# Two attention phases and two sorted expert phases on one core: where block steps enter, how the block lists are computed, and what of the second token phase is issued early

## The edit

It has three parts.

1. `ENTERS` names only `slot` in both token phases. All block steps stand behind the last group's `slot`; none stands among its stages.
2. The steps of the lists are placed one by one (`plan_steps`, `program`): the early list at seven steps per group behind group 23, its moved part at eight per group, the rest list at two steps per block. A step waits for the one before it when it is reached itself. The rest list of `gnn0` is made of two segments per expert, so that the first blocks cover tokens of the first 24 groups. `MOVE_AT` goes from 24 to 32, `FILL_FROM` from 26 to 34; the moved part of the rest list (`row_at` and the packing) goes to 27.5 slots behind the end.
3. `AHEAD` puts the first steps of `gnn1`'s groups 0 to 2 among the blocks 114 to 134 of `exp0`, on all four compute engines. SyncE loads the adjacency and the tokens of the first groups (three and four loads of 256 KB) ahead of the row load 118. Blocks from 122 on use few banks again. Row and block buffers of `exp0` and `exp1` are separated from what `gnn1` needs.

```diff
-MOVE_AT, FILL_FROM = 24, 26
-ENTERS = {
-    "gnn0": ("ln3_weigh", "gate_stats", "gate_apply", "gate_turn", "hid0", "hid3", "logits", "logit_turn", "number", "onehot"),
-    "gnn1": ("rden_turn", "mix", "linear", "gate_stats", "gate_pow", "gate_apply", "gate_copy", "logits", "logit_turn",
-             "index", "onehot"),
+MOVE_AT, FILL_FROM, NEXT_FROM = 32, 34, 118
+MOVED = ("row_at", "b_code", "pack2", "pack4", "words")
+AHEAD = {
+    "POOL": (("mask", 0, 114), ("mask", 1, 115), ("mask_self", 0, 116), ("ln0_pow", 0, 118), ("ln0_pow", 1, 121),
+             ("mask_self", 1, 123)),
+    "DVE": (("ln0_stats", 0, 115), ("ln0_aggr", 0, 115), ("ln0_prep", 0, 115), ("ln0_shift", 0, 119), ("ln0_stats", 1, 120),
+            ("ln0_aggr", 1, 120), ("ln0_prep", 1, 120), ("ln0_shift", 1, 124), ("ln0_stats", 2, 127), ("ln0_aggr", 2, 127),
+            ("ln0_prep", 2, 127)),
+    "ACT": (("ln0_apply", 0, 122), ("xn_copy", 0, 126), ("q_copy", 0, 129), ("k_copy", 0, 130), ("ln0_apply", 1, 130),
+            ("xn_copy", 1, 133), ("v_copy", 0, 134)),
+    "PE": (("xn_turn", 0, 124), ("q", 0, 127), ("k", 0, 128), ("xn_turn", 1, 132), ("v", 0, 133)),
 }
+ENTERS = {"gnn0": ("slot",), "gnn1": ("slot",)}
...
     if engine == "DVE":
-        items.append((slot("rank_base", SEEN[phase] - 1) + 0.5, 3, 0, ("early", 0, 0)))
-        items.append((slot("rank_base", groups - 5) + 0.5, 3, 1, ("early", 1, 1)))
-        items += [(end + len(enters) + 0.5 + 12 * k, 3, k, ("rest", k, k)) for k in range(2)]
...
+        for which in ("early", "rest"):
+            steps = plan_steps(phase, which)
+            for k, step in enumerate(steps):
+                moved = step in MOVED
+                k -= steps.index("row_at") if moved else 0
+                if which == "rest":
+                    at = end + len(enters) + (26.5 if moved else 0.5) + k / 2
+                elif moved:
+                    at = slot("rank_base", groups - 5) + 0.5 + k * STEP[phase] / 8
+                else:
+                    at = slot("rank_base", SEEN[phase] - 1) + 0.25 + (k * STEP[phase] / 7 if k > 1 else k / 4)
+                free.append((at, 3, k, (which, step, step)))
...
+                few = b < MANY_FROM or phase == "exp0" and b >= NEXT_FROM + 4
...
+            def first_loads_of_gnn1():
+                p = phases["gnn1"]
+                seen = 4 * SEEN["gnn0"] + CLASSES["gnn0"] - 1
+                for b in range(seen - OUT_BUFS, seen):
+                    wait_out(sp, "exp0", b)
+                for g in range(ADJ_BUFS):
+                    load_adj(p, g)
+                for g in range(X_BUFS):
+                    load_x(p, g)
...
+                    if (phase, b) == ("exp0", NEXT_FROM):
+                        first_loads_of_gnn1()
...
-                def make(name, ins):
-                    planned[0] += 1
-                    assert planned[0] == plan_at(gate, which, name)
-                    ins.then_inc(plan_dve, 1)
-                    dve.wait_ge(plan_dve, planned[0])
...
+                if planned[0]:
+                    dve.wait_ge(plan_dve, planned[0])
+                planned[0] += 1
+                assert planned[0] == plan_at(gate, which, step)
...
+                elif step == "row_at":
+                    dve.wait_ge(plan_moved, plan_moves(gate, which, 2))
```

More of the change, by code:

```diff
@@ L160, in order, with plan_steps @@
     return first + [(stage, g) for _, _, g, stage in stand if (stage, g) not in first]
+def plan_steps(gate, which):
+    n = CLASSES[gate]
+    first, pairs = which == "early", gate == "gnn1"
+    width = n if first or pairs else 2 * n
+    sums = ("sum_in",) + tuple(f"sum{k}" for k in range((width - 1).bit_length()))
+    if first:
+        head = ("cnt_i", "cnt_s", "nblk") if pairs else ("cnt_i", "mid_i", "cnt_s", "nblk", "mid_s", "mid_lo", "mid_hi")
+    else:
+        head = ("cnt_i", "fill_at", "cleared", "cnt_s", "full", "nblk")
+    place = ("from", "offset", "pick", "starts") + (() if first else ("beyond",)) + ("start_at", "codes", "code_at")
+    used = ("used_to", "used_from", "used") if first else ()
+    return head + sums + ("begins", "past", "begun", "at") + place + used + tuple(
+        step for step in MOVED if step != "pack4" or PER_WORD["exp" + gate[-1]] == 8)
@@ L185, in program @@
-    fixed = [item for _, _, _, item in items if item[0] == "stage"]
-    free = sorted(item for item in items if item[3][0] != "stage")
-    merged, at_of = [], {item[3]: item[0] for item in items}
+        return enters[max(k, 0)] if k < len(enters) else end + k
+    ahead = AHEAD.get(engine, ())
+    taken = {(stage, g) for stage, g, _ in ahead} if phase == "gnn1" else set()
+    fixed = [("stage", stage, g) for stage, g in order(phase, engine, groups) if (stage, g) not in taken]
+    free = [(block_slot(b), 1 if engine == "PE" else 2, b, ("block", b, b)) for b in range(-4, n)]
@@ L188, in program @@
+    free.sort()
+    merged = []
     for item in fixed:
-        while free and free[0][0] < at_of[item]:
+        while free and free[0][0] < slot(*item[1:]):
             merged.append(free.pop(0)[3])
@@ L501, in build @@
         LISTS = [(gate, which) for gate in GNN for which in ("early", "rest")]
-        def steps_of(gate, which):
-            scan = ("sum_in",) + tuple(f"sum{k}" for k in range((CLASSES[gate] - 1).bit_length()))
-            some = ("begins", "used_to", "used_from", "used") if which == "early" else ("begins", "begun", "kept", "both")
-            head = () if which == "early" else ("fill_at", "cleared")
-            return ("cnt_i",) + head + ("cnt_s", "full") + (("nblk",) if which == "rest" else ()) + scan + ("step_of", "past", "started") \
-                + some + ("starts", "start_at", "codes", "code_at") + ("row_at", "b_code", "pack2") \
-                + (("pack4",) if gate == "gnn0" else ()) + ("words",)
         def plan_at(gate, which, step):
             at = LISTS.index((gate, which))
-            return sum(len(steps_of(*one)) for one in LISTS[:at]) + steps_of(gate, which).index(step) + 1
+            return sum(len(plan_steps(*one)) for one in LISTS[:at]) + plan_steps(gate, which).index(step) + 1
         def plan_moves(gate, which, n):
@@ L774, in _ @@
                             put_block(phase, g)
+                        continue
+                    if kind == "ahead":
+                        step(phases["gnn1"], stage, g)
                         continue
@@ L1032, in _ @@
                         block_step(g)
+                    elif kind == "ahead":
+                        step(phases["gnn1"], stage, g)
                     else:
@@ L1145, in block_step @@
                     if b == 0:
-                        phases[GATE_OF[phase]].wait(act, "scores", groups - 1)
+                        phases[GATE_OF[phase]].wait(act, "scores" if two else "linear2", groups - 1)
                     if two and b == 0:
@@ L1180, in _ @@
                     else:
-                        step(phases[name], stage, g)
+                        step(phases["gnn1" if kind == "ahead" else name], stage, g)
         @block.vector
@@ L1514, in make_z @@
                 def make_z(b):
[L1515 removed]
+                    row = row_in[phase][b % ROW_BUFS]
                     wait_row(dve, phase, b)
```

226 lines of the change are left out of this document (129 added, 97 removed).

## The computation

```python
x = x + _L0_gnn_ref(_layernorm(x), adj, ...)   # one-head attention, two linear layers with swish and layer norms
x = x + _L0_ffn_ref(_layernorm(x), ...)        # H = gelu(xf @ W1 + b1); one of 8 experts by argmax of softmax(H @ Wg + bg)
x = x + _L1_gnn_ref(_layernorm(x), adj, ...)   # four-head attention, output projection, relu
x = x + _L1_ffn_ref(_layernorm(x), ...)        # top 2 of 8 experts, each gelu(xf @ w1 + b1) @ w2 + b2, weighted
```

## Where the time went without the edit

| | before |
|---|---|
| runs, us | 1545.94, 1546.34, 1551.78 |
| profiled execution, us | 1557.39 |
| its span, us | 1555.6 |
| TensorE (PE) busy, us (share) | 1406.2 (90%) |
| VectorE (DVE) busy | 1269.0 (82%) |
| ScalarE (ACT) busy | 1258.6 (81%) |
| GpSimd (POOL) busy | 957.4 (62%) |
| mean granted TensorE clock | 0.967 |

### One profiled run, no edit

How to read it: one execution, slowest core, us unless ns; L and a number is a source line. 1 busy time by engine, 2 the same in 40 slices (tenths; PEclk the granted TensorE clock), 3 DMA queues, 4 the chain that set the end, 5 groups by cost and what they waited for, 6 DMA issues and landing times. The chain is left out here.

```text
span 1555.6 us, 49255 instructions
## 1 busy us (share of the span) xinstructions
PE 1406.2 (90%) x12758; PEld 1156.2 (74%) x12790; DVE 1269.0 (82%) x5942; ACT 1258.6 (81%) x4010; POOL 957.4 (62%) x1024
## 2 busy tenths in 40 slices
PE   5899999999998799999959999999988779999997
PEld 4667676776665799999936666666656669999997
DVE  5999999999985566555438999999998768888886
ACT  2899999999996456555559999999988658998986
POOL 2468888788775555454444777777765445555544
PEclk8999999999998899999979999999999889999999
DMA  5643665253101232222221222222201114322221
GB/s 163 170 123 86 210 161 135 82 136 97 55 23 47 55 85 74 70 70 64 75 82 46 63 66 77 64 66 64 66 26 42 36 53 104 88 67 68 62 63 29
DMA packets 161354, 124.96 MB, mean 80 GB/s; under 512 B 19033, under 2 KB 145802, under 8 KB 160062
## 3 DMA queue, kind: packets, MB, share of 16 engines
q1 hardware_dynamic: 141844, 78.90, 18.7%
q0 software_dynamic: 18624, 42.65, 9.6%
q10 hardware_dynamic: 618, 0.27, 0.1%
HBM read 76.55 MB, written 55.81 MB: 85 GB/s over the span
## 5 line engine op out<-in xcount | busy, mean ns | idle before, releaser
L1160 ACT ACTIVATE scored<-bank,cols 128x128 f32<-128x128 f32 x776 | 221.3, 368 | 119.3 <-PE bank L994 83.8
L754 POOL DMA_INDIRECT sorted_gnn<-y_out,slot x256 | 259.8, 1015 | 78.8 <-issue 66.1
L759 POOL DMA_INDIRECT out<-yb,x_in x155 | 156.2, 1008 | 160.2 <-issue 100.3
L1007 PE MATMUL bank<-w_down,scored 128*128 x1552 | 213.6, 281 | 10.1 <-ACT scored L1160 5.3
L731 POOL TENSOR_TENSOR rstd_ln<-ve_ln,half_neg 128x4 f32<-128x4 f32 x160 | 172.1, 1083 | 73.2 <-DVE ve_ln L1254 72.0
L759 POOL DMA_INDIRECT x<-yb,x_in x135 | 132.0, 978 | 137.6 <-issue 70.5
L1007 PEld LDWEIGHTS bank<-w_down,scored 128*128 128x128 f32 x1552 | 193.6, 195 | 16.2 <-issue 14.8
L1080 ACT ACTIVATE prob<-bank,far 128x128 f32<-128x128 f32 x512 | 188.6, 438 | 5.7 <-DVE far L1380 5.7
L1529 DVE SCALAR_TENSOR_TENSOR x_in<-down_b,x_in 128x128 f32<-128x128 f32 x445 | 155.9, 350 | 6.2 <-issue 2.5
L1160 ACT ACTIVATE qT<-bank,cols 128x128 f32<-128x128 f32 x384 | 109.7, 369 | 52.9 <-PE bank L994 47.9
L994 PE MATMUL bank<-xnT,f_w 128*128 128x128 f32 x1080 | 145.4, 278 | 0.2 <-ACT scored L1160 0.2
(11 more groups left out here) (248 smaller groups left out, 3834.7 us busy)
## 6 DMA issues: line engine op xcount, KB each, us to landing
x_in<-sorted_gnn SPq DMA_DIRECT2D x290, 66.5 KB
adj_in<-in_adj SPq DMA_DIRECT2D x64, 256.0 KB
x_in<-in_x SPq DMA_DIRECT2D x32, 256.0 KB
x_plus<-lnf_b SPq DMA_DIRECT2D x8, 1024.0 KB
x_plus<-in_x POOLq DMA_DIRECT2D x8, 1024.0 KB
x_res<-x_plus SPq DMA_DIRECT2D x32, 256.0 KB, 4.1
sorted_gnn<-y_out,slot POOLq DMA_INDIRECT x256
x_in<-x SPq DMA_DIRECT2D x16, 256.0 KB
```

The lines of the kernel that those rows point to most:

```text
L754: pool.indirect_dma_start(sorted_rows[name], bass.IndirectOffsetOnAxis(slot[g % 2][:, t:t + 1], 0), y[:, t, :], None).then_inc(scattered[g ...
L759: pool.indirect_dma_start({"exp0": x2, "exp1": out_rows}[phase], bass.IndirectOffsetOnAxis(row_in[b % ROW_BUFS][:, TOKEN:TOKEN + 1].bitcas ...
L1007: last = pe.matmul(to, hb[b % 3][:, k * each + c, :], row_of(w_down[phase], e * each + c), start=c == 0, stop=c == each - 1)
L1160: last = act.activation(hb[b % 3][:, c, :], bank[place["up", b][0]][:, c * P:(c + 1) * P], ACT.Gelu, bias=cols[:, bass.ds(at, 1)] if two e ...
```

## A guess before measuring

Expert blocks were taken as bound by TensorE's products, with time to be had only where block and group paces break. Terms 2 + 2 + 5.5 + 7 - 6.7 - 6.7 + 8 = 11.1 us gave a 1535.2 us median, range 1520 to 1552.

## Measured

New time over old: 0.9942, so faster.

Seven runs of the changed kernel gave a median of 1541.50 us (1536.72 to 1543.66), seven of the kernel before, on the same chip, 1549.55 us. The ratio is 0.9942, with a 95% interval of 0.9921 to 0.9964: 8 to 9 us faster. The forecast was 11.1 us (1535.2 from 1546.34, a ratio of 0.9928), and 1541.5 lies in its range of 1520 to 1552. The profiled execution took 1543.66 us.

The account below looks back on a forecast made before the run.

Parts of the forecast that it names:

- What bounds it: Mid-`exp0` blocks cost their TensorE products, 1.9 us each; time is to be had only where block or group pace breaks.
- Early lists (+4): `gnn0` and `gnn1`: spreading the early list's burst of steps gains 2.0 us in each, bounds 0 and 3.7 each.
- Blocks out of the last group (+5.5, +7): Ends of `gnn0` and `gnn1`: the last group's chain alone reaches `slot` sooner; gains 5.5 (2 to 8) and 7 us (2 to 10).
- The transport too late (-6.7, twice): `exp0` and `exp1`: VectorE waits 5.9 us at `row_at` for the rest list's transfer; loses 6.7 us each, bounds 3 and 8.5.
- The head (+8): First `gnn1` steps within `exp0`: 17.3 us gained before `prob`, 9.3 paid in blocks, net 8.0 us, bounds 3 and 13.
- The sum: All terms together: 11.1 us gained, 1546.3 us for the profiled execution and 1535.2 us for the median.
- No wait at `row_at`: Rival, expert phases: the list is there in time and both transport losses go, 1521.8 us; chance 0.12.
- The head pays nothing: Rival, end of `exp0`: the head pays for itself and no more, so the 8 goes, 1543.2 us; chance 0.2.
- Steps cost the same wherever they stand: Rival, lists: each step costs 0.21 us even when spread, so the 4 goes, 1539.2 us; chance 0.1.
- Slower: Rival, last groups: the chain doesn't shorten, `slot` at 520.26 and 1244.82, 35.4 us worse, 1570.6 us; chance 0.16.

Follow-up runs that it names:

- early_burst: late_list with the early lists' steps, and their moved parts, in one piece again: 1540.49 us, ratio 0.99 to the kernel before.
- the square above: late_list, old_enters, old_enters_burst, and late_list with the rest lists' steps in one burst: 1527.47, 1536.28, 1537.04 and 1539.19 us.
- late_list: Changed kernel with the moved part of the rest lists nine block steps later, behind block 32 instead of 23: 1527.47 us, ratio 0.9819 to the kernel before.
- no_head: late_list without the early steps, early loads and few banks at the end of `exp0`: 1536.79 us, ratio 0.9873 to the kernel before.
- masks_early: loads_apart with GpSimd's masks five to seven blocks earlier, first power two, six loads one or two: 1522.81 us (0.982), again 1525.78 us (0.9812).
- loads_apart: late_list with the seven 256 KB loads set apart, one ahead of every second row load from 113 to 125: 1529.06 us, ratio 0.9834.
- old_enters: late_list with the old table `ENTERS`, first blocks among the last group's stages again: 1536.28 us, ratio 0.9866 to the kernel before.
- old_enters_burst: old_enters with the rest lists' steps in one burst behind the first blocks: 1537.04 us, ratio 0.989 to the kernel before.

## Review

### Why the prediction was right, point by point

- **What bounds it.** Right: a block costs 1.9 us (140.3 for the 73 from 40 to 113 of `exp0`, 142.1 before), and all that moved lies at the ends of the phases and the stalls.
- **Early lists (+4).** In the intervals 3.2 and 1.2 us. No interval there is over 14 us any more (13.95 at most). In the medians early_burst is 11.4 slower; as its burst is longer than the one of before, how far the term of 4 was too small isn't shown. The Trainium skill's rule ("VectorE: DVE Perf Modes", "The DRAIN you can't avoid") doesn't decide here; the same section says that a next operation that isn't held starts earlier, and the two starts 0.07 us apart agree. Three groups of `gnn1` take 37.7 us at 12.57, the burst adds 4.2 to them, the spread 3.0, and over three groups of `gnn0` the spread gains 3.2.
- **Blocks out of the last group (+5.5, +7).** From group 28 to block 15 or 16 the three profiles give 2.5 to 4.6 and 3.6 to 7.3, with the burst's end in it: 6 to 12 of the 12.5. The step that was off: I put `slot` 20.5 and 13 us behind the mark, it came 23.1 and 14.5 (16.7 and 16.3 for the second in the two other profiles); and the first output 7.5 behind `slot`, it came 9.3 and 11.5 (7.5 and 8.0 in `exp1` in those two). With 15 blocks in 30.35 us the pace of 2.0 held. The first blocks' products ran at low clock, as the windows of the changed kernel show (the window, its length, busy time and count of PE, PEld, DVE, ACT and POOL, then the granted clock, the DMA's share and GB/s). 0.51 is nearly TensorE's lower level of 1.2 GHz, 0.68 a mix of it and 2.4 GHz:

```profile
500.00:510.00 10.00, 8.91 (x52) 8.71 (x53) 5.33 (x26) 3.43 (x12) 5.94 (x6) 0.68 0.11 35
...
1210.00:1220.00 10.00, 6.42 (x29) 5.92 (x30) 5.38 (x22) 3.65 (x13) 3.70 (x4) 0.51 0.10 32
```

  What I had not seen is that this term and the burst's are one: by the square above, neither alone gains anything clear of the noise.
- **The transport too late (-6.7, twice).** Right to half a us in VectorE's wait (5.9 forecast, 5.97 and 5.93 measured) and TensorE's idle time (4.5; 4.08 and 4.43). The stretches lost 6.2 to 8.3 against late_list; behind the first stall a down product took 2.07 us, at a granted clock of 0.61 from 559 to 566. The Trainium skill's page "DMA: Bandwidth & Descriptors" ("Anatomy of one DMA") with its 2.0 us for a transfer would have had VectorE wait for an estimated 3.9; its fit is for transfers that GpSimd issues, and these are SyncE's. Here the first transfer took 3.37 us from its issue to the second's, and the second 2.74 to `row_at`.
- **The head (+8).** Right in sum: 16.6 us gained (17.3 forecast), 7.4 to 8.1 paid between blocks 113 and 134 (9.3). Against no_head, late_list pays only 5.4: no_head's blocks there take 1.6 us longer than before's, at a granted clock of 0.96 instead of 1.00. The 0.1 a block for few banks has no row behind it, and no run tells it apart. Wrong in its parts: "if GpSimd's masks delay a scatter, the ten row buffers take that up". They don't: the power stands behind them and VectorE's shift behind the power, up to 5.31 us; masks_early takes 3 to 5 us off loads_apart's 51.1. Nor do VectorE's pieces just fit in: in all three profiles one of its z, 0.34 us otherwise, takes 1.72 to 1.96 beside GpSimd's mask self step and ends 0.16 us behind it.
- **The sum.** Read off the table, the three profiles against the one of before: early lists 4.4, blocks 6.2 to 11.9, transport -12.7 to -13.7, head 8.6 to 9.3, together 6.5, 8.6 and 11.3 against the 11.1 forecast. The medians gave 8.05; in two of the three profiles it is the blocks' term that falls short.
- **The rivals.** No wait at `row_at`: shown wrong by the trace. The head pays nothing: wrong by no_head. Steps cost the same wherever they stand: wrong by the intervals, which give back 4.4 us. Slower: wrong, `slot` came at 498 and 1209, not at 520 and 1245, 23.1 and 14.5 us behind its mark instead of 37.2 and 32.2.

### What to carry to other kernels

When a step that fetches the result of a transfer is moved, move the transfer's issue by as much: count, in the other engine's queue, which buffer the issue waits for, and set the distance against what the transport took in the trace (10 us here; the change left 4). Of two edits at the same place, ask what each leaves idle: a burst that is cheap where other work stands beside it stops everything once that work is moved away. Steps put early among other work can be held by an engine that doesn't bound the stretch: GpSimd here, whose masks of 1.2 to 1.6 us don't fit into the 0.9 us that a block leaves it.

### What was not expected

- GpSimd stands for 3.5 us ahead of a scatter close to the first mask, in `exp0`, and the profile names no releaser; in masks_early (3.41 us, at 726.75) the pause is no longer next to a mask but it is still there. The mask doesn't bring it: it stands in the kernel before and in no_head, where `exp0` has no mask (L759 and L794 a scatter):

```profile
751.27 0.98 POOL L759 DMA_INDIRECT x<-yb,x_in  x1 [3.53 <-issue]
```

```profile
732.98 0.98 POOL L794 DMA_INDIRECT x<-yb,x_in  x1 [3.53 <-issue]
```

  It is ahead of the 242nd scatter of the execution in every run with the new table of entries and ahead of the 248th in the three with the old one, and a like one stands at the 505th or 512th, in `exp1`. In old_enters and old_enters_burst it comes five to seven blocks behind the masks, and blocks 113 to 134 still take 49.7 and 49.3 us: that it stood next to the masks isn't what the head costs. What it is wasn't tried.
- Single small steps of the early list of `gnn1` grow when spread: 0.18 us became 0.53 to 0.65 in four places and 1.93 in one, the same five in all three profiles of the changed kernel. The last two of them in VectorE's timeline of the changed kernel, and then GpSimd's in the same stretch (L763 and L768 a mask, L776 a power):

```profile
1140.23 0.53 DVE L1538 TENSOR_SCALAR past<-sums,index_p 128x28 f32<-128x28 f32 x1
...
1140.97 1.93 DVE L1540 TENSOR_SCALAR at_block<-lower,index_p 128x28 f32<-128x28 f32 x1
```

```profile
1139.18 1.54 POOL L763 TENSOR_SCALAR no_edge<-adj_in 128x512 bf16<-128x512 int32 x1
1140.67 1.06 POOL L776 TENSOR_TENSOR rstd_ln<-ve_ln,half_neg 128x4 f32<-128x4 f32 x1
1141.70 1.15 POOL L768 TENSOR_TENSOR no_edge<-no_edge,off_diag 128x512 bf16<-128x512 bf16 x1
```

  `past` ends at 1140.76 and the first of these at 1140.72; `at_block` at 1142.90 and the last at 1142.85. The three others, too, end 0.04 or 0.05 us behind an instruction of GpSimd. In the burst of before a step took 0.16 to 0.24, and GpSimd stood idle there, up to 1140.00:

```profile
1140.00 0.61 POOL L741 COPY sw<-rden 128x512 f32<-128x512 f32 x1 [6.83 <-DVE rden L1389]
```

  The Trainium skill ("SBUF — State Buffer", "SBUF: two separate sides") has VectorE and GpSimd share one pair of ports, which one of them holds for its whole instruction while the other is blocked; of VectorE's operations this takes only those in a two-port mode or with two inputs from SBUF. The ends of these steps agree; in which mode they ran, no trace here shows. It is read off the traces and wasn't tried. The five steps are 3.4 us longer in all (4.30 less five times 0.18), about the 3.0 that the spread still costs over three groups; that the two are the same time isn't shown.
